# Cross-attention with top-32 and a quantised feed-forward: Wk on another queue, the folded Wkq in halves, other orders on every engine

### What does this kernel compute?

```python
def read(query, mem, Wq, bq, Wk, bk, Wv, bv, Wo, bo):      # query (1, 2048, 256), mem (1, 1601, 256)
    q, k, v = query @ Wq.T + bq, mem @ Wk.T + bk, mem @ Wv.T + bv
    s = jnp.einsum('btd,bsd->bts', q, k) / 16
    vals, idx = jax.lax.top_k(s, 32)                        # all others become -inf
    attn = softmax(masked(s, vals, idx))
    return jnp.einsum('bts,bsd->btd', attn, v) @ Wo.T + bo

def bitlinear(x, w, b):                                     # w1 (1024, 256), w2 (256, 1024)
    x = rmsnorm(x)
    xq = round(x * 127 / max|x| of the row), scaled back
    wq = clip(round(w / mean|w|), -1, 1) * mean|w|
    return xq @ wq.T + b

x = x + read(layernorm(x), ctx, ...)
out = x + bitlinear(gelu(bitlinear(layernorm(x), w1, b1)), w2, b2)
```

### What does the change do?

The load of Wk is issued second on the SP queue, behind that of Wq, and no longer on ScalarE's queue; the first tile's x is loaded ahead of the second context chunk. WARM is 11 instead of 7. The fold of Wkq and its evictions go by two halves of 128 columns, in a bank each, and the keys of a half wait for their half alone. The lists of all engines are in another order; the start and the end of TensorE's and VectorE's are shown.

```diff
-WARM = 7
+WARM = 11
...
-            def fold_queries():
+            def fold_queries(h):
 
                 pe.wait_ge(wq_in, 16)
                 pe.wait_ge(wk_in, 16)
-                bank = fill("wkq", EARLY)
+                bank = fill(("wkq", h), EARLY)
                 for j in range(DC):
                     for o in range(DC):
-                        ins = pe.matmul(bank[:, j * D:(j + 1) * D], W_rows["k"][:, o, j * P:(j + 1) * P],
-                                        W_rows["q"][:, o, :], start=(o == 0), stop=(o == DC - 1))
-                full(ins, "wkq")
+                        ins = pe.matmul(bank[:, j * P:(j + 1) * P], W_rows["k"][:, o, j * P:(j + 1) * P],
+                                        W_rows["q"][:, o, h * P:(h + 1) * P], start=(o == 0), stop=(o == DC - 1))
+                full(ins, ("wkq", h))
...
                 if (c, o) == (0, 0):
                     pe.wait_ge(edge_ready, 2)
-                    wait_drained(pe, "wkq")
+                if c == 0:
+                    wait_drained(pe, ("wkq", o))
...
             warm()
             fold_query_shift()
-            fold_queries()
+            fold_queries(0)
+            fold_queries(1)
             fold_key_bias()
             project_keys(0, 0)
+            fold_values()
             project_keys(0, 1)
-            fold_values()
+            project_keys(1, 0)
+            turn_queries(0)
+            project_keys(1, 1)
             fold_value_bias()
-            project_keys(1, 0)
-            project_keys(1, 1)
-            turn_queries(0)
             project_keys(2, 0)
+            project_keys(2, 1)
+            project_keys(3, 0)
+            scores(0, 0)
+            project_keys(3, 1)
...
-            turn_y1_tile(14)
             weighted(15, 2)
             weighted(15, 3)
+            turn_y1_tile(14)
+            down(10)
+            down(11)
             up(14, 0)
+            turn_y2(12, 0)
             up(14, 1)
-            down(11)
-            turn_y2(12, 0)
+            turn_y1_tile(15)
             turn_y2(12, 1)
+            up(15, 0)
+            turn_y2(13, 0)
+            up(15, 1)
             hold_clock(23)
...
             sp.dma_start(W_rows["q"][:, :, :], Wq.rearrange("(p c) d -> p c d", c=DC)).then_inc(wq_in, 16)
+            sp.dma_start(W_rows["k"][:, :, :], Wk.rearrange("(p c) d -> p c d", c=DC)).then_inc(wk_in, 16)
             load_context(0)
+            load_x(0)
             load_context(1)
-            load_x(0)
...
-            def take_folded_queries():
-
-                wait_full(act, "wkq")
+            def take_folded_queries(h):
+
+                wait_full(act, ("wkq", h))
                 act.wait_ge(wk_shift_ready, 1)
                 for j in range(DC):
-                    act.activation(wkq_high[:, j, :], bank("wkq")[:, j * D:(j + 1) * D], ACT.Identity,
+                    act.activation(wkq_high[:, j, h * P:(h + 1) * P], bank(("wkq", h))[:, j * P:(j + 1) * P], ACT.Identity,
                                    bias=wk_shift[:, j:j + 1]).then_inc(wkq_high_ready, 1)
...
-            act.dma_start(W_rows["k"][:, :, :], Wk.rearrange("(p c) d -> p c d", c=DC)).then_inc(wk_in, 16)
...
-            def leave_folded_queries():
-
+            def leave_folded_queries(h):
+
+                cols = slice(h * P, (h + 1) * P)
+                dve.wait_ge(wkq_high_ready, (h + 1) * DC)
                 for j in range(DC):
-                    dve.wait_ge(wkq_high_ready, DC)
-                    ins = dve.scalar_tensor_tensor(wkq_low[:, j, :], banks[place["wkq"][0]][:, j * D:(j + 1) * D],
-                                                   wk_shift[:, j:j + 1], wkq_high[:, j, :], ALU.add, ALU.subtract)
-                drain(ins, "wkq")
+                    ins = dve.scalar_tensor_tensor(wkq_low[:, j, cols], banks[place["wkq", h][0]][:, j * P:(j + 1) * P],
+                                                   wk_shift[:, j:j + 1], wkq_high[:, j, cols], ALU.add, ALU.subtract)
+                drain(ins, ("wkq", h))
...
             leave_context(0)
-            leave_folded_queries()
+            leave_folded_queries(0)
+            leave_folded_queries(1)
+            ln1_stats(0)
             leave_context(1)
...
             gelu_max(12)
             gelu_max(13)
+            attended(15)
+            moments(15)
+            centre(15)
             output(10)
             tile_dequant_1(14)
-            attended(15)
+            tile_scales_1(15)
             hidden(14, 0)
-            moments(15)
+            tile_spread_1(15)
+            quantise_1(15)
             hidden(14, 1)
-            centre(15)
```

More of the change, by code:

```diff
@@ L494, in _ @@
             scores(2, 0)
+            turn_weights(0, 0)
             scores(2, 1)
-            turn_weights(0, 0)
+            project_values(6)
+            turn_weights(0, 1)
             scores(2, 2)
-            turn_weights(0, 1)
+            turn_weights(0, 2)
             scores(2, 3)
-            turn_weights(0, 2)
             scores(3, 0)
+            turn_weights(0, 3)
             scores(3, 1)
-            turn_weights(0, 3)
-            project_values(6)
+            turn_queries(2)
             scores(3, 2)
+            scores(3, 3)
             weighted(0, 0)
-            scores(3, 3)
-            turn_queries(2)
+            turn_weights(1, 0)
             weighted(0, 1)
-            turn_weights(1, 0)
+            scores(4, 0)
             turn_weights(1, 1)
             weighted(0, 2)
+            weighted(0, 3)
             turn_weights(1, 2)
-            weighted(0, 3)
+            scores(4, 1)
             turn_weights(1, 3)
@@ L564, in _ @@
             up(2, 0)
+            scores(6, 3)
+            up(2, 1)
+            scores(7, 0)
             turn_weights(5, 0)
+            turn_weights(5, 1)
+            up(3, 0)
+            up(3, 1)
             scores(7, 1)
-            turn_weights(5, 1)
             turn_weights(5, 2)
-            up(2, 1)
-            up(3, 0)
+            turn_queries(4)
+            down(0)
+            weighted(5, 0)
             scores(7, 2)
             scores(7, 3)
-            up(3, 1)
-            turn_queries(4)
-            weighted(5, 0)
             weighted(5, 1)
-            down(0)
             turn_weights(5, 3)
@@ L584, in _ @@
             turn_weights(6, 2)
-            scores(8, 1)
-            scores(8, 2)
-            turn_weights(6, 3)
             weighted(6, 0)
             weighted(6, 1)
+            scores(8, 1)
+            turn_weights(6, 3)
+            weighted(6, 2)
             turn_y1(2)
-            weighted(6, 2)
             weighted(6, 3)
+            scores(8, 2)
             up(4, 0)
+            up(4, 1)
             scores(8, 3)
-            up(4, 1)
+            up(5, 0)
+            up(5, 1)
+            turn_weights(7, 0)
+            turn_weights(7, 1)
             scores(9, 0)
[L597 to L602, removed]
             down(2)
-            scores(9, 2)
             weighted(7, 0)
             turn_weights(7, 2)
-            scores(9, 3)
+            scores(9, 1)
+            scores(9, 2)
             turn_weights(7, 3)
+            down(3)
             weighted(7, 1)
@@ L692, in _ @@
             up(10, 1)
+            scores(15, 0)
             up(11, 0)
-            scores(15, 0)
+            turn_weights(13, 0)
             up(11, 1)
-            turn_weights(13, 0)
+            turn_weights(13, 1)
+            scores(15, 1)
             down(8)
-            turn_weights(13, 1)
+            turn_weights(13, 2)
+            down(9)
+            scores(15, 2)
             weighted(13, 0)
[L700 to L703, removed]
             weighted(13, 1)
@@ L811, in _ @@
             turn_counts(3)
-            load_x(4)
+            load_residual(4)
             turn_counts(4)
-            turn_counts(5)
-            load_residual(4)
-            load_x(5)
             load_residual(5)
             turn_y2(0)
+            turn_counts(5)
             load_residual(6)
             turn_y2(1)
+            load_x(5)
             turn_counts(6)
+            load_x(6)
             load_residual(7)
             turn_counts(7)
-            load_x(6)
             turn_y2(2)
+            load_residual(8)
+            turn_y2(3)
+            store(0)
             turn_counts(8)
-            load_residual(8)
-            store(0)
-            turn_y2(3)
+            load_residual(9)
             turn_counts(9)
+            store(1)
             turn_y2(4)
-            store(1)
-            load_residual(9)
             turn_y2(5)
+            load_x(7)
             load_residual(10)
             turn_counts(10)
+            load_residual(11)
+            turn_counts(11)
             store(2)
-            load_x(7)
-            turn_counts(11)
+            store(3)
+            store(4)
             turn_y2(6)
-            store(3)
-            load_residual(11)
-            store(4)
+            load_residual(12)
+            turn_y2(7)
+            turn_counts(12)
```

(343 more changed lines are left out.)

408 lines of the change are left out of this document (178 added, 230 removed).

### Where does the old version spend its time?

The page is one execution under the profiler, slowest core; times in us unless marked ns, Lnnn a source line. Parts: engine busy times, 40 slices in busy tenths (PEclk is TensorE's granted clock), DMA queues, the critical chain, the costliest instruction groups (busy, mean ns, idle before and its releaser), DMA issues.

```text
span 268.8 us, 5319 instructions
## 1 busy us (share of the span) xinstructions
PE 259.5 (97%) x1497; PEld 229.4 (85%) x1497; DVE 227.6 (85%) x978; ACT 214.1 (80%) x320; POOL 152.4 (57%) x228
## 2 busy tenths in 40 slices
PE   6899999999999999999999999999999999999975
PEld 6799999988988898889888879988988879878854
DVE  3454798979889998999988978998899999998895
ACT  3248666884438989998999898988998989799873
POOL 3244308960285658795884799464862675483232
PEclk9979999999999999999999999999999999999999
DMA  7973100010000003400031215200700050042002
GB/s 213 327 270 100 55 7 20 1 43 17 24 21 22 0 4 84 92 3 22 20 60 42 39 26 112 61 4 0 177 1 1 3 118 23 20 79 60 22 20 78
DMA packets 25454, 15.37 MB, mean 57 GB/s; under 512 B 16272, under 2 KB 24464, under 8 KB 25424
## 3 DMA queue, kind: packets, MB, share of 16 engines
q1 hardware_dynamic: 24720, 13.97, 19.7%
q0 software_dynamic: 272, 0.79, 1.3%
q10 hardware_dynamic: 432, 0.26, 0.3%
HBM read 9.77 MB, written 2.10 MB: 44 GB/s over the span
## 4 chain that ended last, share of the span: by engine, by line
PE 83%; DVE 8%; issue 3%; DMA 3%; POOL 1%; DVEq 0%; ACT 0%; ACTq 0%; POOLq 0%
PE bank L398 28%; PE score L258 24%; PE bank L266 10%; PE bank L258 7%; PE bank L429 4%; PE bank L453 3%; DVE cand L1731 3%; DMA w_k<-in_L_xattn_Wk 2%; DVE e_all L1766 1%; PE score L266 1%; PE bank L276 1%; PE score L429 1%; DMA counts_row<-counts 1%; PE bank L419 1%; PE bank L347 1%
## 5 line engine op out<-in xcount | busy, mean ns | idle before, releaser
L398 PE MATMUL bank<-vo,pT 128*128 128x257 f32 (+1 forms) x416 | 97.0, 380 | 0.0
L398 PEld LDWEIGHTS bank<-vo,pT 128*128 128x128 f32 (+1 forms) x416 | 76.2, 190 | 10.3 <-ACT pT L1281 0.2
L1731 DVE MAX8 cand<-s_sb 128x8 f32<-128x50 f32 (+1 forms) x512 | 62.3, 201 | 7.1 <-ACT s_sb L1234 4.4
L258 PE MATMUL score<-k_high,q_low 128*128 128x400 f32 (+1 forms) x128 | 49.7, 388 | 0.0
L258 PE MATMUL score<-k_low,q_high 128*128 128x400 f32 (+1 forms) x128 | 44.3, 346 | 0.0
L258 PE MATMUL score<-k_high,q_high 128*128 128x400 f32 (+1 forms) x128 | 44.0, 344 | 0.0
L1281 ACT ACTIVATE pT<-bank 128x512 f32<-128x512 f32 x64 | 31.7, 514 | 13.2 <-PE bank L266 13.1
L1011 POOL TENSOR_TENSOR g<-g,b_bc 128x512 f32<-128x512 f32 x24 | 32.1, 1354 | 9.9 <-ACT g L1306 9.8
L1234 ACT ACTIVATE s_sb<-score 128x400 f32<-128x400 f32 x64 | 31.3, 505 | 7.9 <-PE score L258 6.8
L266 PE MATMUL bank<-ident,e_all 128*128 128x128 f32 (+1 forms) x208 | 31.5, 273 | 0.5 <-DVEq L1805 0.4
L1766 DVE SCALAR_TENSOR_TENSOR e_all<-s_sb,best,e_all 128x1601 f32<-128x1601 f32 x16 | 30.5, 1904 | 1.2 <-ACT e_all L1273 1.2
(11 more groups left out here) (160 smaller groups left out, 509.4 us busy)
## 6 DMA issues: line engine op xcount, KB each, us to landing
x_in<-in_x SPq DMA_DIRECT2D x16, 128.0 KB, 2.1
w_sb<-in_L_ffn_w SPq DMA_DIRECT2D x2, 1024.0 KB, 11.0
x_res<-in_x SPq DMA_DIRECT2D x16, 128.0 KB, 2.2
out<-o_sb SPq DMA_DIRECT2D x16, 128.0 KB, 2.1
ctx_sb<-in_ctx SPq DMA_DIRECT2D x3, 400.0 KB, 5.9
b_bc<-in_L_ffn_b POOLq DMA_DIRECT2D x1, 512.0 KB, 3.7
ctx_sb<-in_ctx SPq DMA_DIRECT2D x1, 401.0 KB, 8.5
w_q<-in_L_xattn_Wq SPq DMA_DIRECT2D x1, 256.0 KB, 2.9
```

What stands on the lines that cost most here:

```text
L258: ins = pe.matmul(out, a, b, start=(i == 0), stop=(i == len(steps) - 1))
L398: ins = pe.matmul(bank[:, 0:DV], pT[0:n, t % 2, b * P:(b + 1) * P], vo[0:n, b, :], start=(b == 0), stop=(b == SB - 1))
L1731: ins = dve.max(cand[:, t % 2, k:CAND:PIECES], s_sb[:, t % 2, k * PIECE:end])
```

### What were the times without the change?

| what | us |
|---|---|
| median of three runs (266.3 to 271.06) | 268.58 |
| profiled execution, its own time | 270.61 |
| its span | 268.8 |
| TensorE (PE) busy in the span | 259.5 (97%) |
| VectorE (DVE) busy | 227.6 (85%) |
| ScalarE (ACT) busy | 214.1 (80%) |
| GpSimd (POOL) busy | 152.4 (57%) |

### Faster or slower?

Run time went down by 0.63%.

Over 17 runs each, the changed kernel took 266.6 us (265.16 to 268.36) and the kernel before 270.54 us (266.3 to 272.26). The ratio on record is 0.9937, with a 95% interval of 0.9908 to 0.9965. It takes as comparable only the runs of before up to 1.5% above the fastest, 266.3 us: these are the eight fastest of 17, with a median of 268.65 us. The medians of all runs stand at 266.6 / 270.54 = 0.985.

A forecast was written before the change was run, and what follows sets the result against it. The prediction took TensorE to bound the kernel, busy for 259.5 of 268.8 us, with time to gain only at the two ends. 268.6 - 1.7 - 1.7 - 0.7 = 264.5, plus 0.3 for waits, made 264.8 us, between 262.0 and 268.0.

The forecast's parts named there:

- the base of the sum: The kernel-before time of 268.6 us from which the prediction subtracted its savings.
- The start itself: From warming through the folds to the first keys: keys begin near 11.0 us, 1.7 us gained.
- The fall of the clock: Granted clock of 0.68 from 13.70 to 19.00 us: if it no longer drops, another 1.7 us gained.
- such waits: Waits of the new order, counted as 0.3 us given back.
- The end: VectorE's 4.6 us from the sum of tile 15 to its quantisation: the new order takes away 0.7 us.
- The middle: The many moves between the two ends: counted as nothing, TensorE's idle time there being about one microsecond.

### Why was the prediction half right?

The prediction said that only the two ends of TensorE's work could give time, forecast 3.8 us less (268.6 to 264.8 us), and gave 262.0 to 268.0 us as the range. The kernel took 266.6 us: faster and inside the range, but by the ratio on record, which sets it against the eight fastest of 17 executions of the kernel before, only by 0.63% (0.35% to 0.92%), where 1.4% was forecast.

**The main cause of the gain is TensorE's clock in the first 20 us.** With 11 instead of 7 warming products and nothing else, the kernel before took 267.04 us instead of 270.71, 3.67 of the about 4 us. In that trace the first fold starts even 0.15 us later, but its eight products take 0.95 us instead of 1.87, and the granted clock stays at 1.00 from 14 to 19 us, where it had been at 0.68. The ten executions of that kernel agree: seven with a mean granted clock of 0.999 or 1.000 took 266.69 to 267.29 us, three with 0.987 or 0.994 took 268.52 to 269.53 us. The warming itself, two instructions in the trace for each product, shows the two levels: with Wk's other queue, the halves and 11 warming products under the old orders, its instructions start 0.21 us apart up to 4.83 us, at 1.2 GHz, and 0.11 us apart from 4.99 us, at 2.4 GHz. In the three traces with 11 products the pace doubles between 4.8 and 5.9 us, while the warming runs or just as it ends; 7 products end at 4.41 us, and the kernel before then stood still until 5.72 us and went through both folds at the slow pace. In three other traces with 7 products the clock was up behind the pause all the same (first fold in 1.02 to 1.05 us), so the longer warming is not the only way to it. The Trainium skill, "TensorE: Matmul & The Clock Gate", Part 1, says that the slow clock is the default state and that activity lifts it; the traces agree, since the warming's instructions begin 0.21 us apart in all of them and, where there are 11 products, speed up at the end of the warming. The same part of the Trainium skill puts the cost of the ramp below 1% of a typical kernel's span. Ahead of the keys the trace agrees: the longer warming saved 2.19 us there, 0.8% of 270.61 us. Another 1.60 us came behind it, because the clock did not fall a second time, and the two together are 1.4%.

**The step that failed is the base of the sum.** It took savings that were read off a profiled execution of 270.61 us, with the late clock and the fall of the clock in it, from a median of three runs of 268.58 us, as if every execution had both to lose. Over 17 runs the kernel before has a median of 270.54 us, so the profiled execution was a usual one and the three runs were lucky. Its eight fastest executions have a median of 268.65 us, close to the base of the sum, and from that the change took about 2 us and not 3.8; what the clock did in them no trace shows. From 270.6 us the same 3.8 us lead to 266.8 us, and 266.6 was measured, but that agreement is in part luck, as the terms were off in both directions. In the two traces the lead is 3.45 us at the keys and 4.80 us at the last down projection (263.94 against 259.14), and the execution times differ by 4.03 us only: the changed kernel's time exceeds its span by 2.58 us, that of the kernel before by 1.81.

**The start itself: right mechanism, too small.** The prediction let the keys begin near 11.0 us, a gain of 1.7; they began at 9.28 instead of 12.73, so this term was 3.45 us. TensorE was fast when the first fold began, and the sixteen half-width products ended near 8.6 us, not at 9.5 to 10.3. The fall of the clock, counted at another 1.7 us, disappeared as was hoped; with the longer warming alone its end was worth 1.60 us (a lead of 2.19 us at the keys and 3.79 at the first score). Part of it was lost again: a new wait of 0.69 us for Wo opened, because the value fold moved ahead of the second half of the keys, while 0.3 us had been counted for such waits.

**The end: 0.7 us forecast, found there and given back elsewhere.** VectorE's link from the sum of tile 15 to its quantisation did shrink, from 4.64 to 3.70 us. From the last attention product (250.35 us before, 245.32 after) to the last down projection, TensorE stands still for 1.13 us instead of 1.83, 0.70 us less. The stretch is still 13.82 us long instead of 13.59, mainly because eight products of an earlier tile's down projection were moved into it. Against the new start with the old orders little is left of that: from the first fold to the last down projection that kernel needs 253.47 us and the changed one 253.35.

**The middle: right.** The new orders with the old start took 270.22 us, a ratio of 0.9968 (0.9923 to 1.0013), and the new start with the old orders took 266.39 us. The hundreds of moves are worth nothing that these runs can tell.

**The parts do not add.** The warming alone saved 3.67 us (ratio 0.9883), Wk's other queue with the halves 3.1 us by the medians of all runs (267.38 against 270.47) and about 0.6% by the ratio on record (0.9941), and all three edits of the start 4.3 us (266.39 against 270.71). In the traces both ways lead to the same thing, an early fast clock: one fills the pause behind the warming, the other shortens it from 1.32 to 0.65 us. A shorter pause is no guarantee, though: in single traces with 7 warming products the first fold ran at the slow pace behind a pause of 0.88 us and at the fast one behind 1.92 us. With the clock up anyway, the queue and the halves are worth about 0.7 us, by closing the pause ahead of the keys.

What stays open: only one execution of each kernel left a trace. That the kernel before spreads from 266.3 to 272.99 us because the clock rises at different points is what the traces suggest; the traces of its other executions, which would show it, don't exist, and their mean granted clocks (0.975 to 1.000) do not decide it, because the column reads 1.00 through a slow start too. With Wk on the other queue and nothing else, four runs had a median of 267.52 us (ratio 0.99, 0.9825 to 0.9975), and the only trace, of the slowest of them, has the late clock: how the shorter wait alone brings its gain is not shown. Nor is it shown where the time outside the span comes from, which is 1.76 to 3.00 us in the 17 executions of the changed kernel and 1.74 to 1.85 us in 32 of the kernel before.

### What carries over to other kernels?

Where TensorE bounds a kernel, what is won in its first microseconds can arrive at the end whole (with the longer warming alone, 3.79 us at the first score and 3.91 at the last down projection), so fill the pause between the warming and the first real work rather than ending the warming early. Subtract savings from the execution in which they were read, not from another median. When a kernel's runs spread by 2%, ask what the profiled one had that the others may not.

### What did the runs show of the hardware that was not expected?

- The column of the granted clock can hide a slow start: the first 5 us of the kernel before read 1.00 in the windows, while the instructions of its warming start 0.21 us apart; the same instructions start 0.11 us apart once the clock is up. The pace of equal instructions tells more.
- The same seven warming products led to different clocks: the eight products of the first fold took 1.87 and 1.84 us in two traces, and 1.02, 1.05 and 1.02 us in three. With eleven it was 0.95 us in all three traces.
- A pause of 1.10 us ahead of the keys came before a fall of the clock in the kernel before, and before none in the same kernel with eleven warming products.
